# Matmuls with unread results on TensorE, at the end of the projections and ahead of the first cells' scores

**Profile.** The page is one execution under the profiler, slowest core; times in us unless marked ns, Lnnn a source line. Parts: engine busy times, 40 slices in busy tenths (PEclk is TensorE's granted clock), DMA queues, the critical chain, the costliest instruction groups (busy, mean ns, idle before and its releaser), DMA issues. The chain is left out here.

```text
span 618.2 us, 10417 instructions; the slowest of 8 cores (606.3 to 618.2 us)
## 1 busy us (share of the span) xinstructions
PE 538.7 (87%) x3740; PEld 202.8 (33%) x3740; DVE 466.0 (75%) x1197; ACT 364.9 (59%) x426; POOL 59.7 (10%) x92
## 2 busy tenths in 40 slices
PE   0999968999999999999999999999999867857567
PEld 0657641222222222222222222222222223246555
DVE  3783849558999999999999999989999334145344
ACT  1465535445667766877776777868779754701011
POOL 6410112000101000101000000000000011011011
PEclk9999985557999999999999999999999997967779
DMA  8269960810034000016000000031000393099971
GB/s 242 98 187 181 304 200 15 95 28 18 35 50 73 18 19 2 17 31 91 2 19 2 17 2 18 2 90 66 1 19 1 70 206 100 18 131 180 180 146 47
DMA packets 52101, 46.69 MB, mean 76 GB/s; under 512 B 4881, under 2 KB 50194, under 8 KB 52050
## 3 DMA queue, kind: packets, MB, share of 16 engines
q1 hardware_dynamic: 49010, 40.26, 32.7%
q0 software_dynamic: 1200, 3.93, 1.7%
q10 hardware_dynamic: 1840, 1.84, 1.1%
HBM read 27.00 MB, written 18.88 MB: 74 GB/s over the span
## 5 line engine op out<-in xcount | busy, mean ns | idle before, releaser
L1332 ACT ACTIVATE prob<-score,expscale 128x1024 f32<-128x1024 f32 (+3 forms) x320 | 300.9, 985 | 128.0 <-PE score L1213 78.3
L1357 DVE TENSOR_REDUCE pmax<-slot 128x1 f32<-128x512 f32 x384 | 242.9, 684 | 13.8 <-PE slot L1180 12.1
L1180 PE MATMUL slot<-kst,qst 64*128 64x512 f16 (+3 forms) x640 | 191.3, 371 | 19.6 <-DVE pmax L1352 6.2
L1208 PE MATMUL score<-qst,kst 64*128 64x512 f16 (+3 forms) x640 | 157.5, 362 | 2.4 <-ACT prob L1332 1.8
L1227 PE MATMUL acc<-prob,val 128*32 128x512 f32 (+3 forms) x1280 | 156.3, 561 | 0.2 <-ACT yt L1316 0.2
L1352 DVE CUSTOM_DVE_ANT_0 sums<-slot,mask_qk 128x256 bf16<-128x256 f32 (+3 forms) x256 | 111.9, 486 | 19.0 <-PE slot L1180 17.3
L1180 PEld LDWEIGHTS slot<-kst,qst 64*128 64x128 f16 x640 | 47.4, 95 | 200.3 <-DVE pmax L1357 114.1
L1208 PEld LDWEIGHTS score<-qst,kst 64*128 64x128 f16 x640 | 36.3, 95 | 28.1 <-ACT prob L1332 13.9
L1303 POOL DMA_DIRECT2D y_scratch<-yt x15 | 8.3, 555 | 379.1 <-ACT yt L1316 379.1
L1633 ACT ACTIVATE y2t<-obank 128x512 f32<-128x512 f32 x8 | 4.8, 597 | 63.9 <-PE obank L1542 63.9
L1213 PE MATMUL score<-mask_kq,pick 128*128 128x128 f16 x256 | 38.8, 237 | 0.0
(11 more groups left out here) (151 smaller groups left out, 393.0 us busy)
## 6 DMA issues: line engine op xcount, KB each, us to landing
y_scratch<-yt POOLq DMA_DIRECT2D x15, 256.0 KB, 2.7
kst<-k_scratch SPq DMA_DIRECT2D x24, 128.0 KB, 4.9
qst<-q_scratch SPq DMA_DIRECT2D x24, 128.0 KB, 6.4
m_kst<-ka_part_scratch SPq DMA_DIRECT2D x24, 128.0 KB, 9.3
m_qst<-qa_part_scratch SPq DMA_DIRECT2D x24, 128.0 KB, 9.8
x_all<-x_in SPq DMA_DIRECT2D x4, 512.0 KB, 9.0
xn_scratch<-xn SPq DMA_DIRECT2D x4, 512.0 KB, 6.3
q_scratch<-part SPq DMA_DIRECT2D x8, 256.0 KB, 4.0
```

Source lines behind the costliest of these rows:

```text
L1180: last = nc.tensor.matmul(slot[w % SLOTS][:, at:at + wd], qst[c % BUFS][rows_of(h), column(n, h), P * i:P * (i + 1)], kst[seg][rows_of(h), ...
L1208: last = nc.tensor.matmul(score[half][:, e, 0:wd], keys, qst[c % BUFS][rows_of(h), column(n, h), t0:CH], start=True, stop=not diag)
L1332: nc.scalar.activation(prob[(2 * b + half) % (2 * PROBS)][:, :, 0:wd], score[half][:, :, 0:wd], ACT.Exp, scale=first.expscale[:, :]).then_ ...
L1357: last = nc.vector.tensor_reduce(dst, src, AX.X, ALU.max)
```

**Starting point.**

| | before |
|---|---|
| time, median of 3 runs | 620.1 us (618.63 to 632.89) |
| the profiled execution | 619.88 us |
| span of its slowest core (core 0) | 618.2 us |
| spans of the 8 cores | 606.3 to 618.2 us |
| mean granted TensorE clock of the cores | 0.913 to 0.942 |
| busy, core 0 | PE 538.7, DVE 466.0, ACT 364.9 us |

**Computes.**

```python
xn = _layernorm(x)                                       # x: 4 x 2048 x 256
q, k = split(xn @ W_attn); v = heads(xn)
scores = einsum('bhtd,bhsd->bhts', q, k) * scale         # causal
y = softmax(scores) @ v
e = v[:, :, 1:, :] - y[:, :, :-1, :]
qa = -leaky_relu(-q[:, :, 1:, :] * scale, 0.02); ka = sigmoid(0.02 * k2 * scale)
y2 = tril(qa @ ka.T) @ e                                 # shifted by one row
out = x + merge(y) @ W_proj + merge(y2) @ W_proj + ffn(xn)
```

**Patch.** At the end of the projection stage TensorE runs 20 matmuls of 128x512 float16 into a bank that nothing reads. In the attention stage it runs one such matmul ahead of each half block of scores in the first two chunks (eight cells), into the score buffer that the scores then overwrite.

```diff
+        BRIDGE = 20
...
+                for _ in range(BRIDGE):
+                    nc.tensor.matmul(bank[0][:, :], part[:, 0, 0, 0:P], part[:, 0, 0, :], start=True, stop=True)
...
+    FILLED = 2
...
                     pe.wait_ge(exp_done, START + 2 * b + half - 1)
+                    if c < FILLED:
+                        nc.tensor.matmul(score[half][:, 0, :], first.k[:, 0, 0:P], first.k[:, 0, :],
+                                         start=True, stop=True)
                     for e in range(2):
```

**Predicted.** The bound was taken to change with TensorE's granted clock: TensorE limits core 0 from 108 to 146 us, and both TensorE and VectorE are nearly full later. 620.1 - 10 + 4 = 614 us, range 605 to 623 us.

**Effect.** New time over old: 1.039, so slower.

| | before | after |
|---|---|---|
| time, median | 619.7 us (618.63 to 632.89) | 644.5 us (637.58 to 646.88) |
| ratio to before | | 1.039, 95% interval 1.028 to 1.050 |
| the profiled execution / its span | 619.88 / 618.2 us (core 0) | 642.52 / 640.8 us (core 3) |
| spans of the 8 cores | 606.3 to 618.2 us | 622.7 to 640.8 us |
| mean granted TensorE clock | 0.913 to 0.942 | 0.926 to 0.961 |

A forecast was written before the change was run, and what follows sets the result against it.

The forecast's parts named there:

- The cost of a filler: Attention's first eight cells: 0.21 us per added 512-column matmul, 20 us of streaming for 96, with 4 us on the path.
- How much room TensorE had: From 156 to 216 us: TensorE (56.38) and VectorE (56.23 of 60 us) nearly full, only a third of 13.4 us counted.
- The full clock from 110 us at the latest, for 8 to 11 us: Early attention, 108 to 146 us: full clock would save core 0 12.3 us; slowest core gains 8 to 11 us.
- The fillers of the first four cells would fit beside the other engines: First four attention cells: added matmuls fit beside VectorE and ScalarE, which have room, so no cost was counted.
- The 20 matmuls at the end of the projections cost nothing: Between projections and attention: they fill TensorE's idle time before the stage and cost about nothing.
- The way to slower: Attention: all fillers land on a full TensorE, 20 us against 12 gained, giving 628 us; slower by over 2%: chance 0.06.

**Why the prediction was wrong.**

The forecast was 614 us, a small gain; the kernel took 644.5 us against 619.7, a ratio of 1.039 (1.028 to 1.050). The main cause is the matmuls with unread results ahead of the half blocks, above all the 64 in the second four cells: with these alone the kernel took 630.3 us against 620.6, and each of those four cells took 3.4 to 4.3 us longer, 15.8 us in all; with them taken out of the whole change the time came back to 619.9 us.

- **The cost of a filler (wrong, the step that failed).** The forecast took 0.21 us of streaming for each filler, from what a second score of 512 columns added, and put a third of the second four cells' share, 4 us, on the path. It measured 15.8 us, or 0.25 us each. Two things were missed. A filler spans all 128 rows of the array, and stands between matmuls of 64 rows each, the scores and the peaks (scores whose row maxima VectorE takes): 0.32 us pass from its start to the next score's, 0.215 for the columns and 0.105 for the change of shape, at which the trace has a weight load of 0.10 us that starts with the matmul and not ahead of it. And a peak and a score, which before started at the same time on the two halves of the rows, now ran one behind the other. The runs show both: fillers of a quarter of the columns still cost 8.3 us there, and fillers of the same columns on 64 rows, whose weights are loaded while other matmuls run, cost only 3.7, with 621.4 us for the whole kernel against 620.6.
- **How much room TensorE had (half right).** The forecast read both TensorE and VectorE as nearly full from 156 to 216 us (56.4 and 56.2 of 60 us) and still counted on two thirds of the fillers to fit. The room was small: with the fillers TensorE was busy 59.8 of 60 us from 186 to 246 us on core 2, against 56.8 before, and VectorE's work in it fell from 56.3 to 48.4 us. Nor does a filler stand where TensorE waits: each is issued behind the wait for the score buffer, right ahead of the scores. What it would cost ahead of that wait was not measured.
- **The full clock from 110 us at the latest, for 8 to 11 us (the price about right, the clock and the time wrong).** The clock fell again at 93 to 97 us on every core. Six cores had it back by 114 to 118 us, but two stayed at the half clock for 61 us, where the slowest core of before had been so for 58. On such a core the first four cells got no help, and nearly all of the 32 fillers ran at the half clock: the fourth cell ended at 182.3 us against 166.4 on the slowest core of before, 15.9 us later, where the forecast had it 10 us earlier. The slowest core sets the time. What the full clock is worth was forecast well: with the 20 matmuls alone, a core that had it back by 116 us ended its fourth cell 9.6 us earlier than the same core before, at the half clock until 146.5 us.
- **The fillers of the first four cells would fit beside the other engines (wrong).** The forecast put their 32 at nothing. With the 20 matmuls alone a core with a mean clock of 0.89 ran 30 activations from 108 to 146 us; with those 32 fillers added, one at 0.93 ran 26, and its fourth cell ended 7.1 us later. The better clock and the fillers' own time cancel: with both, and no fillers in the second four cells, the kernel took 619.9 us against 619.0, a ratio of 1.001 (0.997 to 1.006).
- **The 20 matmuls at the end of the projections cost nothing (right).** Alone they gave 617.5 us against 619.0, a ratio of 0.997 (0.993 to 1.002). They fill time in which TensorE stood idle between the stages. The clock fell 3 to 7 us later than before, behind them, once the sparse first peaks ran (TensorE busy 12 to 13 of 16 us from 92 to 108 us).
- **The way to slower (right in kind, too small).** It was said to be all 96 fillers on a full TensorE with 20 us of streaming against a gain of 12, for 628 us. Streaming alone was too low a price for the fillers, and the gain didn't come to the slowest core.
- **What stays open.** Why some cores stay at the half clock for 60 us and others, with the same instructions, for 20 us, wasn't settled. Such cores go with the 6 us between the whole change and the fillers alone (638.4 us): with a core whose mean clock was 0.919 to 0.926 the whole change took 642.5 to 646.9 us, and 637.6 us in its one run without. Whether the 20 matmuls ahead bring such cores about was not tested.

**What to carry to other kernels.**

A matmul that only keeps TensorE busy is not free where TensorE is near its limit: price it by what stands around it, from start to start, and give it the same number of rows as its neighbours, so that it doesn't part matmuls that run side by side, and its weights can be loaded while they run. Put such matmuls only where TensorE truly waits (here, between the stages, where 20 of them cost nothing), and ask what the slowest core gains, not the mean one: a mean clock that rose came here with a longer time. A clock that is won can be less than what it is paid with, and the granted clock alone doesn't show which.

**What the runs showed that was not expected.**

- The change from 128-row to 64-row matmuls takes about 0.105 us at the full clock, by fillers of 512 columns (0.32 against 0.215) and of 128 (0.16 against 0.054) alike. At it the weight load (0.10 us) starts with its matmul (both at 251.31 us), where a filler of the neighbours' shape had its weights loaded 0.21 us ahead (227.73, then 227.94).
- TensorE can be busy for all of 38 us by the records and stay at the half clock (core 3 after, 108 to 146 us). With fillers of 128 columns seven of eight cores stayed so until about 150 us, against two of eight with fillers of 512 (one profile of each).
- The fillers of 512 columns did hold a clock that was won. Before, five of the eight cores had the full clock back at 114 to 115 us and lost it again at 127 to 129 us, for 10 to 31 us. With the fillers (all 96, with or without the 20 matmuls, or the first 32) no core that had it back by 120 us lost it again before 180 us.
